# Choosing experts in two steps, and a norm cut in halves, in the layer-0 loop of a fused two-layer kernel

**Trace summary.** The page is one execution under the profiler, slowest core; times in us unless marked ns, Lnnn a source line. Parts: engine busy times, 40 slices in busy tenths (PEclk is TensorE's granted clock), DMA queues, the critical chain, the costliest instruction groups (busy, mean ns, idle before and its releaser), DMA issues.

```text
span 904.7 us, 18830 instructions
## 1 busy us (share of the span) xinstructions
PE 833.5 (92%) x6221; PEld 605.8 (67%) x6221; DVE 611.2 (68%) x1531; ACT 581.2 (64%) x1868; POOL 458.6 (51%) x503
## 2 busy tenths in 40 slices
PE   3999898978399899997989999999999999999996
PEld 3545444533277588886767777777777777777773
DVE  4477877786777376664667667666677666766674
ACT  4656645544367576675566776867777667777664
POOL 5343657755432245562657456374573664733341
PEclk9965856565589999998999999999999999999999
DMA  7210111000357356542000000100100101000000
GB/s 198 87 47 13 42 42 33 21 21 21 91 185 225 107 145 190 163 143 67 17 10 16 4 17 7 31 18 2 39 10 5 43 4 34 16 1 13 1 13 24
DMA packets 51521, 49.03 MB, mean 54 GB/s; under 512 B 8273, under 2 KB 37985, under 8 KB 51425
## 3 DMA queue, kind: packets, MB, share of 16 engines
q1 hardware_dynamic: 47328, 39.44, 14.6%
q0 software_dynamic: 4096, 8.40, 3.2%
HBM read 31.04 MB, written 16.78 MB: 53 GB/s over the span
## 4 chain that ended last, share of the span: by engine, by line
PE 77%; DVE 10%; issue 6%; POOL 4%; ACT 2%; DMA 0%; DVEq 0%; ACTq 0%; POOLq 0%
PE bank L1697 12%; PE bank L1691 8%; PE pair L1961 8%; PE bank L2036 7%; PE bank L1693 7%; PE bank L1692 7%; PE bank L2051 6%; PE pair L1761 3%; PE bank L1751 2%; PE pair L1691 2%; PE pair L1692 2%; PE pair L1693 2%; DVE fzone L1549 2%; PE bank L2010 2%; PE bank L1772 2%
## 5 line engine op out<-in xcount | busy, mean ns | idle before, releaser
L1043 ACT ACTIVATE fzone<-pair,fzone 128x128 f32<-128x128 f32 x512 | 181.9, 383 | 84.2 <-DVE fzone L1534 84.2
L694 POOL TENSOR_TENSOR fzone<-fzone 128x512 f32<-128x512 f32 x128 | 133.1, 1041 | 148.3 <-DVE fzone L1539 147.6
L1697 PE MATMUL bank<-ident,fzone 128*128 128x128 f32 x884 | 145.8, 291 | 18.5 <-ACT fzone L769 7.8
L1697 PEld LDWEIGHTS bank<-ident,fzone 128*128 128x128 f32 x884 | 108.5, 148 | 56.3 <-issue 22.9
L603 POOL DMA_INDIRECT routed<-fzone,idx x64 | 65.7, 1027 | 96.4 <-issue 88.0
L1043 ACT ACTIVATION_READ_ACCUMULATOR fzone<-pair,fzone 128x1 f32 x512 | 114.3, 223 | 0.0
L1544 DVE COPY fzone<-bank 128x512 f32<-128x512 f32 x128 | 88.4, 691 | 28.6 <-PE bank L1697 27.7
L1483 DVE SCALAR_TENSOR_TENSOR rzone<-bank,rzone 128x512 fp32r<-128x512 f32 x92 | 63.4, 691 | 47.4 <-ACT rzone L954 46.6
L1534 DVE TENSOR_REDUCE fzone<-pair 128x4 f32<-128x512 f32 x128 | 82.4, 685 | 18.4 <-PE pair L1961 18.3
L664 POOL DMA_INDIRECT fzone<-yout,gidx x64 | 62.9, 984 | 58.3 <-issue 40.9
L954 ACT ACTIVATE rzone<-bank 128x512 fp32r<-128x512 f32 x92 | 55.0, 598 | 47.9 <-PE bank L1693 47.7
(11 more groups left out here) (303 smaller groups left out, 1874.7 us busy)
## 6 DMA issues: line engine op xcount, KB each, us to landing
fzone<-in_L_ffn_w_dram SPq DMA_DIRECT2D x46, 256.0 KB, 3.0
fzone<-routed SPq DMA_DIRECT2D x23, 256.0 KB, 3.9
yout<-fzone SPq DMA_DIRECT2D x23, 256.0 KB, 4.0
routed<-fzone SPq DMA_DIRECT2D x17, 256.0 KB, 3.2
fzone<-in_ctx_dram SPq DMA_DIRECT2D x16, 256.0 KB, 3.0
fzone<-in_x_dram SPq DMA_DIRECT2D x8, 256.0 KB, 3.0
out_dram<-fzone SPq DMA_DIRECT2D x7, 256.0 KB, 2.4
routed<-fzone,idx POOLq DMA_INDIRECT x64, 2.3
```

The costliest lines, as they stand in the source:

```text
L694: gp.tensor_tensor(pr[Q % 4], pr[Q % 4], pm[Q % 4][:, 2, :].unsqueeze(2).to_broadcast([P, HQ, P]), ALU.mult).then_inc(p_ready.sem, 1)
L1043: last = sc.activation(pr[Q % 4][:, c, :], ABANK[i][:, P * c:P * c + P], ACT.Exp, bias=m[:, 0, c:c + 1], accum_out=m[:, 1, c:c + 1])
L1697: last = pe.transpose(dst[:, P * b:P * b + P], src[:, b, :], ident[:])
```

**Timings so far.**

| what | value |
|---|---|
| measured time, median of 3 (lowest to highest) | 910.97 us (907.53 to 912.07) |
| the profiled execution's own time | 906.61 us |
| its span in the trace | 904.7 us |
| mean granted TensorE clock | 0.896 |
| TensorE matmuls busy in the span | 833.5 us (92%) |
| VectorE busy | 611.2 us (68%) |
| ScalarE busy | 581.2 us (64%) |
| GpSimd busy | 458.6 us (51%) |
| 113 to 226 us (layer-0 loop): matmuls busy | 100.72 of 113 us |
| 407 to 900 us: matmuls busy, granted clock | 474.46 of 493 us, 0.99 |

**Task.**

```python
x = x + L0_xattn(layernorm(x), ctx, ctx, Wi_w, Wi_b, Wf_w, Wf_b, gn_w, gn_b)
x = x + L0_ffn(layernorm(x), gate_w, w1, w2)
x = x + L1_xattn(layernorm(x), ctx, ctx, w_q, w_k, w_v, w_o)
x = x + L1_ffn(layernorm(x), Win, bin_, W1, b1, W2, b2, Wout, bout)

# L0_xattn(q, k, v): 8 heads of 16, each with decay gates
itilde = gate_in @ Wi_w.T + Wi_b ; ftilde = gate_in @ Wf_w.T + Wf_b
csum = cumsum(log_sigmoid(ftilde))
Dtilde = where(causal, csum[:, None] - csum[None, :], -inf) + itilde
max_d = max(Dtilde) ; D = exp(Dtilde - max_d)
Ctilde = (qh @ kh.T) * D / sqrt(16)
Htilde = Ctilde @ vh / (maximum(abs(sum(Ctilde)), exp(-max_d)) + 1e-6)
out = (Htilde - mean) / sqrt(var + 1e-5) * gn_w + gn_b     # per head

# L0_ffn: 8 experts, each token goes to its two best
top_vals, top_idx = top_k(x @ gate_w, 2)
top_w = softmax(top_vals)
final = sum over the two experts e of top_w * (relu(x @ w1[e]) @ w2[e])
```

**Patch.** The pieces are the same, in another order. On VectorE, `choose` has three parts: the maxima and indices stay in step 7, the one-hots and `chosen` go to step 0 of the next t behind `weigh`, and the weights with `slots` to step 1. On TensorE the rank goes from step 0 to step 1, and so behind the gates; the last turning of head outputs goes from step 1 to step 2, with its copy on ScalarE. The second norm's reciprocal root on GpSimd goes ahead of the sends of step 1, and the masked queries from step 1 to step 3. Both norms' four activations of a group are cut into halves, in two steps, each behind the step's exponential. On VectorE the first norm's moments go from step 4 to step 2, and the division of the head norm from step 3 to step 4.

```diff
@@ GpSimd: the loop
+                    if 0 <= q < NG and k == 1:
+                        rsqrt(1, q)
                     if k >= 1 and 0 <= r < NG:
                         send(r, k - 1)
...
-                    if 0 <= f < NG and k == 1:
+                    if 0 <= f < NG and k == (1 if t < 0 else 3):
                         masked_queries(f)
-                    if 0 <= q < NG and k == 2:
-                        rsqrt(1, q)
@@ ScalarE
-            def normalise(i, g, src, dst, ready):
+            def normalise(i, g, src, dst, ready, part=slice(0, G)):
                 act.wait_ge(ln_rstd[i].sem, ln_rstd[i].at(g))
-                for b in range(G):
+                for b in range(G)[part]:
                     last = sc.activation(dst[:, b, :], src[:, b, :], ACT.Identity, bias=nbias[i][:, b:b + 1],
                                          scale=rstd[i][:, b:b + 1])
-                last.then_inc(ready.sem, 1)
+                if part.stop == G:
+                    last.then_inc(ready.sem, 1)
+
+            HALVES = [slice(0, G // 2), slice(G // 2, G)]
...
                     elif k == 3:
-                        if 0 <= q < NG:
-                            normalise1(q)
...
                     elif k == 6:
...
-                        if 2 <= n < NG:
-                            normalise0(n)
...
                     if 0 <= U + 1 < SLOTS * NG:
                         decayed(U + 1)
+                    if 0 <= q < NG and k in (2, 3):
+                        normalise1(q, HALVES[k - 2])
...
                     elif k == 1:
+                        if 0 <= f < NG:
+                            values0(f)
+                    elif k == 2:
                         if 0 <= p < NG:
                             head_rows(p, G - 1)
-                        if 0 <= f < NG:
-                            values0(f)
...
+                    if 2 <= n < NG and k in (5, 6):
+                        normalise0(n, HALVES[k - 5])
@@ VectorE
+            def divide_heads(g):
+                gn.link(v.tensor_tensor(hn, hs[g % 2][:, :, 0:D0], wide(sm[:, 2, :]), ALU.mult))
...
                     gn.link(v.reciprocal(sm[:, 2, :], sm[:, 1, :]))
-                    gn.link(v.tensor_tensor(hn, h[:, :, 0:D0], wide(sm[:, 2, :]), ALU.mult))
...
                     tp.link(v.tensor_copy(topf, topi[:, :, 0:2]))
+                elif part == 1:
                     v.tensor_tensor(oh[:, g, 0], expert_no[:], wide2(topf[:, :, 0]), ALU.is_equal)
...
                     if k == 0 and 0 <= r < NG:
-                        slots(r)
                         choose(r, 1)
                     if k == 1 and 0 <= q < NG:
                         moments1(q)
+                    if k == 1 and 0 <= r < NG:
+                        slots(r)
+                        choose(r, 2)
                     if k == 2 and 0 <= f < NG:
                         gate_rows(f, 0)
+                    if k == 2 and 2 <= n < NG:
+                        moments0(n)
...
                     if k == 4:
-                        if 2 <= n < NG:
-                            moments0(n)
                         if 0 <= p < NG:
+                            divide_heads(p)
                             head_norm(p, 1)
...
+            choose(NG - 3, 1)
             moments1(NG - 2)
             slots(NG - 3)
...
@@ TensorE
                     if k == 0:
-                        if 0 <= r < NG:
-                            rank(r)
                         if 0 <= f < NG:
                             gates(f)
                     elif k == 1:
+                        if 0 <= r < NG:
+                            rank(r)
+                    elif k == 2:
                         if 0 <= p < NG:
                             turn_outputs(p, G - 1)
```

More of the change, by code:

```diff
@@ L764, in weights_high, with normalise0 @@
                 sc.activation(w_hi[w][:], w_s[w], ACT.Copy, scale=(D1 ** -0.5, 1.0, 1.0)[w]).then_inc(split_high, 1)
-            def normalise(i, g, src, dst, ready):
+            def normalise(i, g, src, dst, ready, part=slice(0, G)):
                 act.wait_ge(ln_rstd[i].sem, ln_rstd[i].at(g))
-                for b in range(G):
+                for b in range(G)[part]:
                     last = sc.activation(dst[:, b, :], src[:, b, :], ACT.Identity, bias=nbias[i][:, b:b + 1],
                                          scale=rstd[i][:, b:b + 1])
-                last.then_inc(ready.sem, 1)
-            def normalise0(g):
+                if part.stop == G:
+                    last.then_inc(ready.sem, 1)
+            HALVES = [slice(0, G // 2), slice(G // 2, G)]
+            def normalise0(g, part=slice(0, G)):
                 act.wait_ge(xh_turned.sem, xh_turned.at(g - 1))
-                normalise(0, g, x0[g % 4], xh, xh_ready)
+                normalise(0, g, x0[g % 4], xh, xh_ready, part)
             def queries(g):
@@ L850, in head_rstd, with normalise1 @@
                 sc.activation(sm[:, 7, :], sm[:, 6, :], ACT.Exp, scale=-0.5).then_inc(gn_root.sem, 1)
-            def normalise1(g):
+            def normalise1(g, part=slice(0, G)):
                 act.wait_ge(xh2_turned.sem, xh2_turned.at(g - 2))
                 act.wait_ge(sent[g % 3].sem, sent[g % 3].at(g // 3 - 1))
-                normalise(1, g, x1[:, g], xh2[g % 3], xh2_ready)
+                normalise(1, g, x1[:, g], xh2[g % 3], xh2_ready, part)
             def tokens2(g):
@@ L1459, in _ @@
             head_norm(NG - 1, 0)
+            divide_heads(NG - 1)
             head_norm(NG - 1, 1)
-            choose(NG - 3, 1)
+            choose(NG - 3, 2)
             head_norm(NG - 1, 2)
@@ L1467, in _ @@
             choose(NG - 2, 0)
+            choose(NG - 2, 1)
             slots(NG - 2)
-            choose(NG - 2, 1)
+            choose(NG - 2, 2)
             fold_mlp()
             choose(NG - 1, 0)
+            choose(NG - 1, 1)
             weight_low(0)
@@ L1511, in _ @@
                 if u == 0:
-                    choose(NG - 1, 1)
+                    choose(NG - 1, 2)
                     fold_last()
```

**After the run.** Slower: a run takes 1.6% more time than it did.

The changed kernel took 926.55 us, the median of four runs (917.5 to 929.99), and the kernel before, beside it, 911.52 us. The ratio is 1.0161 with a 95% interval of 1.0089 to 1.0232: slower by 1.6%, 15.0 us. The forecast was 900 us, faster.

What follows compares the result with a forecast made beforehand. It took a ring of engines, TensorE in it nearly all the time, to bound the layer-0 loop. Boundary and second norm summed to about 9 us, the clock added 2 us, against later sends and slots: 900 us, range 888 to 911.

Steps and rivals of the forecast that it cites:

- a ring with TensorE in it: Layer-0 loop: a ring of engines bounds it, TensorE in it nearly all the time, at half clock in long stretches.
- The boundary of groups, 8 us less 1.5: Layer-0 group boundaries: gates start about 1.7 us sooner, 5 x 1.7 = 8 us, less about 1.5 us for the first tail.
- the sends start a step later: GpSimd: sends start a step later, named as counting against the gain, with no size of its own.
- The second norm, 2.7 us and as much again: Second norm in the loop: sooner root and halves behind exponentials remove the 2.7 us wait and perhaps as much again.
- The clock, 2 us: TensorE in the loop: if full clock lasts longer, each such stretch gives some 0.7 us; 2 us added.
- The prediction's other side: TensorE's changed rhythm loses three full-clock bursts, some 8 us, beside late slots: 917 us; slower by over 0.5% given 0.14.

**Why the prediction was wrong.**

**Main cause.** The change puts GpSimd's first work of a group behind results which VectorE has only in the second of a group's eight steps: the first of the eight indirect sends waits for slots that come a step later, and the second norm's root, now ahead of that send, waits for moments. GpSimd executes in its program's order and had little room, so such a wait lengthens the groups of the layer-0 loop. Each of the two is enough: with the choice of experts and its slots a step later alone the kernel took 928.14 us, with the root alone moved ahead of the first send 928.76 us, and the kernel before, beside both, 910.8 us. The whole change took 926.55 us. The losses do not add, because in the whole the root is computed while the slots are awaited: in one group VectorE had the moments at 163.20 and the slots at 164.08 us, and the root was done at 165.17. GpSimd waited 2.43 us for the moments there, where it waited 6.05 us for the slots with the choice alone (3.7 us more than it had stood idle there before) and 4.17 us for the moments with the root alone. The period from one group's residual to the next was 26.56 us before, 28.71 in the whole, 30.78 and 29.98 us in the two parts. The largest loss is in the second period, where the sends begin: the first send started 11.3 us after the residual and not 4.9, and the period went from 27.00 to 33.17 us, 6.2 of the 10.1 us that the six periods lost together.

**What bounds the loop.** The prediction named a ring with TensorE in it and counted TensorE's waits as the time to be won. The step that failed is this one: it put sends that start a step later, and a root ahead of them, at no cost, as if GpSimd were free. GpSimd is listed as busy for 51% of the span, and for 18.48 of 26.56 us in one group. But a send that is shown busy for 1.0 us is followed by the next send only 2.8 us after its start, so the eight sends, two roots, masks, spread rows, affine rows and residual nearly fill the group. Two more small powers on GpSimd that nothing waits for, some 2.1 us a group, took the kernel from 912.84 to 918.27 us. In a group where TensorE was busy for only 25.07 of 28.80 us they showed in full; over six groups they cost 0.9 us each, and part of that may be the clock, 0.57 in the loop against 0.61. TensorE was not out of it: in the kernel before it was busy at half clock for all of the first of six groups (27.20 us) and for 28.42 of 28.76 us of the third, and idle for 1.9 to 3.6 us in the four others. The Trainium skill, "Perfetto Trace Analysis", "Identifying the Most-Contended Engine", calls the occupancy percentage a fair measure of how near GpSimd is to its limit; here it was not: it was busy for 70% of that group, and three gaps between sends took 5.9 of the other 8.1 us.

**The boundary of groups, 8 us less 1.5.** The prediction took TensorE's wait for `chosen`, 1.7 us at each boundary, as time to be won (it named six boundaries and counted five). The wait did vanish from the loop (6.7 us in four before), and the gates did start ahead of it; in the tail the waits for `chosen` rose from 7.8 to 11.0 us. The wait was seen rightly and no gain is left to be seen, since the sends that depended on the same pieces came later. The prediction said against itself that the sends start a step later, and gave that no price; with the choice of experts and its slots alone a step later the kernel was as slow as with the whole change.

**The second norm, 2.7 us and as much again.** The prediction counted TensorE's wait for the norm's rows. It fell from 2.7 us to 1.2, and the exponentials are no longer held there. But the root that was to make this possible was bought with GpSimd's order: with the norm's halves and the masks moved and the root left behind the second send the kernel took 914.72 us, with the root ahead 932.69 us.

**The clock, 2 us.** The prediction hoped for longer stretches at full clock. It went the other way: 18 of 64 decay matmuls at full clock and not 25. The prediction's other side (917 us by lost bursts beside late slots; 8 us on 911 would be 919) had the sign, and named the slots without a price. The clock alone does not explain the loss: with the second norm's part of the change alone, groups with six of eight decay matmuls at full clock took about 30 us, against 22.8 us for such a group of the kernel before. It may matter beside it. With the sends of the changed kernel a step later, so that a send fills the wait for the moments, the time was 925.53 us. The six periods of the loop fell from 170.77 to 166.73 us and not to the 160.68 of before. The wait was gone in one group of the middle, where TensorE was then busy for 26.31 of 27.39 us at half clock, but 7.96, 1.62 and 2.74 us of it were left in three others. How the missing 6 us divide between the waits left and the clock is not shown.

**What stays open.** The first norm's halves made ScalarE wait 2.3 us a group for their root, in three groups of the changed kernel; with the first norm put back there the time was still 924.07 us. No run put both the slots and the root back in the whole change, so that they account for all of its 15 us is argued from the parts and from the rows of GpSimd. With the root alone put back, behind the sends, it took 941.83 us: the first send then waited 8.08 us for the slots, and ScalarE 3.82 us for the root. With the choice alone TensorE waited 7.8 us in six for VectorE's products, and what these waits cost by themselves was not measured. The profiled loops differ by 10.1 us and the medians by 15.0. The first norm's earlier moments and halves took the kernel to 915.59 us alone (ratio 1.0055, 1.0015 to 1.0095), with periods no longer than before; whether its small loss comes from the start of the loop, which differs between the profiled runs, was not settled. Nor was a version tried in which both the slots and the root come sooner on VectorE.

**What to carry to other kernels.**

Before reordering, write down for each in-order engine the row of its starts over one period, and add the spacing from start to start, gaps marked as issue included; an engine that is listed as busy for half of the time can have little room. On such an engine do not put what is ready late ahead of what is ready. Where the slots were ready, the late root ahead of the first send cost 17.9 us; where the slots were late too, the root behind them cost more (941.83 against 926.55 us). When a change lets one engine run sooner by making another's input a step later, price the input on the engine that consumes it.

**What the hardware showed beside.**

The start of the loop is not the same in all profiled runs. Up to 27 us both profiled kernels had started the same TensorE instructions at the same times to 0.02 us; then the kernel before went to full clock and the changed one did not. The rows are from the timelines of TensorE, before and then after; the granted-clock column reads 1.00 in both there, the durations tell the clock:

```profile
26.20 0.79 PE L1751 MATMUL bank<-rzone 32*128 32x512 f32 x1
27.20 0.43 PE L1772 MATMUL bank<-fzone 128*32 128x128 f32 x8
...
27.88 0.50 PE L1751 MATMUL bank<-rzone 32*128 32x512 f32 x1
```

```profile
26.19 0.79 PE L1765 MATMUL bank<-rzone 32*128 32x512 f32 x1
27.35 0.66 PE L1786 MATMUL bank<-fzone 128*32 128x128 f32 x8
...
28.47 0.79 PE L1765 MATMUL bank<-rzone 32*128 32x512 f32 x1
```

The first residual then came at 61.54 us in one and at 70.78 us in the other. Of the other nine profiled runs two (one a variant of the changed kernel, one of the kernel before) had it at some 61.6 us and seven at 69.8 to 72.4 us, so it doesn't belong to the change; it is 9.2 of the 20.2 us between the two profiled spans. Whether it is part of why the runs of the kernel before spread, from 900.7 to 918.32 us, is not shown. The Trainium skill, "TensorE: Matmul & The Clock Gate", Part 1, says that the point at which the clock rises varies between runs of one kernel. These rows, of two kernels that were alike up to there, agree with it; no single kernel here shows both starts.
